# The end of a group in a state-space mixer, laid into four steps of the next group

**Profiler page.** The page is one execution under the profiler, slowest core; times in us unless marked ns, Lnnn a source line. Parts: engine busy times, 40 slices in busy tenths (PEclk is TensorE's granted clock), DMA queues, the critical chain, the costliest instruction groups (busy, mean ns, idle before and its releaser), DMA issues.

```text
span 2220.8 us, 40025 instructions
## 1 busy us (share of the span) xinstructions
PE 1929.8 (87%) x12079; PEld 1542.3 (69%) x12083; DVE 1646.0 (74%) x3846; ACT 1395.3 (63%) x3599; POOL 974.0 (44%) x1025
## 2 busy tenths in 40 slices
PE   5898888866994679999899998999989998799995
PEld 5565555646672558888778887788877886577772
DVE  4667677765345779999899998999989997754444
ACT  1455455541341568888877888788887886245550
POOL 0121212221672115555456665566654766187550
PEclk8898999885997889999999999999999999899998
DMA  4158585769234034444334544345434452745547
GB/s 131 45 182 323 184 318 215 284 244 404 91 103 163 10 115 156 151 150 150 122 131 152 169 168 139 129 162 173 167 124 134 159 170 72 216 142 176 159 147 279
DMA packets 143440, 372.59 MB, mean 168 GB/s; under 512 B 22112, under 2 KB 67552, under 8 KB 140928
## 3 DMA queue, kind: packets, MB, share of 16 engines
q1 hardware_dynamic: 128016, 328.36, 42.7%
q0 software_dynamic: 15216, 41.67, 5.5%
HBM read 232.68 MB, written 137.27 MB: 167 GB/s over the span
## 4 chain that ended last, share of the span: by engine, by line
PE 57%; DVE 14%; DMA 7%; ACT 7%; SPq 5%; POOL 5%; issue 3%; POOLq 1%; DVEq 0%; ACTq 0%
PE bank L2167 12%; PE bank L2223 7%; PE bank L2604 5%; PE bank L2195 5%; DMA out_weights_normed<-w_out 4%; DVE cv L2334 4%; PE bank L2216 3%; PE bank L2208 3%; PE bank L1093 3%; PE bank L2641 2%; ACT l_mat L2258 2%; PE bank L2181 2%; PE bank L1122 2%; POOL w_lo L867 2%; PE bank L2190 1%
## 5 line engine op out<-in xcount | busy, mean ns | idle before, releaser
L2167 PE MATMUL bank<-h_hi,wi 128*128 128x512 f32 x1024 | 404.7, 436 | 1.3 <-ACTq L151 1.3
L2258 ACT ACTIVATE l_mat<-l_mat,cum_tok 128x128 f32<-128x128 f32 x1024 | 315.1, 424 | 0.0
L2334 DVE SCALAR_TENSOR_TENSOR cv<-bank,cw,cv 128x511 f32<-128x511 f32 (+2 forms) x384 | 287.3, 748 | 32.1 <-ACT cv L2264 13.5
L2387 POOL TENSOR_TENSOR xdec<-xdt,dec_tok 128x384 f32<-128x384 f32 x128 | 107.9, 843 | 387.2 <-DVE xdt L2324 353.9
L2402 POOL TENSOR_TENSOR yg<-yd,sgt 128x512 f32<-128x512 f32 x128 | 227.2, 1775 | 45.6 <-DVE yd L2341 45.6
L2223 PE MATMUL bank<-wo,yg 128*128 128x256 f32 x1024 | 242.4, 380 | 1.5 <-POOL yg L2402 1.5
L2167 PEld LDWEIGHTS bank<-h_hi,wi 128*128 128x128 f32 x1024 | 196.2, 192 | 62.5 <-issue 23.9
L2167 PE MATMUL bank<-h_lo,wi 128*128 128x512 f32 x512 | 204.0, 398 | 0.0
L2223 PEld LDWEIGHTS bank<-wo,yg 128*128 128x128 f32 x1024 | 184.8, 190 | 21.9 <-POOL yg L2402 1.9
L2395 POOL TENSOR_TENSOR gates<-gates,sq 128x512 f32<-128x512 f32 x128 | 164.2, 1282 | 71.9 <-ACT sq L2275 71.8
L2249 ACT ACTIVATE y_off<-bank,e_tok 128x64 f32<-128x64 f32 x768 | 170.8, 323 | 7.9 <-PE bank L2216 7.6
(11 more groups left out here) (416 smaller groups left out, 4544.1 us busy)
## 6 DMA issues: line engine op xcount, KB each, us to landing
sorted_rows<-blank SPq DMA_DIRECT2D x16, 4644.0 KB, 31.8
wi<-in_weights_split SPq DMA_DIRECT2D x128, 512.0 KB, 3.8
l_mat<-running_sums SPq DMA_DIRECT2D x128, 512.0 KB, 4.9
experts_got<-chosen_rows SPq DMA_DIRECT2D x32, 512.0 KB, 8.7
wo<-out_weights_normed SPq DMA_DIRECT2D x128, 128.0 KB, 2.0
experts_xt<-sorted_rows SPq DMA_DIRECT2D x127, 129.0 KB, 2.3
w_raw<-in_wi SPq DMA_DIRECT2D x32, 256.0 KB, 2.6
in_weights_split<-w_hi SPq DMA_DIRECT2D x32, 256.0 KB, 2.9
```

The costliest lines, as they stand in the source:

```text
L2167: mm = e.matmul(dst[:, :], l, r[:, k, tok], start=(n == 0), stop=(n == 3 * KD - 1))
L2258: last = e.activation(part, part, ACT.Relu, bias=cum_tok[:, c, hh, bass.ds(w.g, 1)], scale=-1.0)
L2334: e.scalar_tensor_tensor(out=cv[:, w.two, n:SEQ], in0=PSX[w.two][:, 0:SEQ - n], scalar=cw[:, bass.ds(w.f, 1), TAPS - 1 - n], in1=cv[:, w.t ...
```

**Timings so far.**

| | us |
|---|---|
| median of 3 runs | 2222.38 (2221.57 to 2225.27) |
| the profiled execution, its own time | 2222.63 |
| span of its profile | 2220.8 |
| TensorE busy | 1929.8 (87%) |
| VectorE busy | 1646.0 (74%) |
| ScalarE busy | 1395.3 (63%) |
| GpSimd busy | 974.0 (44%) |

**Reference program.**

```python
def ssm_forward(input_states, ...):                  # per group b of 512 tokens
    proj = input_states @ in_proj_w.T
    gate, hBC, dt = jnp.split(proj, [INTER, INTER + CONV_DIM], axis=-1)
    ...                                              # causal convolution, silu, chunked scan -> y
    y = y.reshape(b, s, INTER)                       # INTER = 4096
    yg = y * jax.nn.silu(gate)
    var = jnp.mean(yg * yg, axis=-1, keepdims=True)
    yn = norm_w * (yg * jax.lax.rsqrt(var + EPS))
    return yn @ out_proj_w.T                         # back to 256 columns
...
x = x + ga * ssm_forward(h, ...)
h = _layernorm(x, axis=-1) * (1 + cb) + sb
x = x + gb * experts(h, ...)                         # routing: top 6 of 32 experts, needs x of the line above
```

**Modification.** For the first three groups the end is no longer between two steps but inside the next four steps of the following group; the fourth group's end stays as it was. In the first of these steps ScalarE copies the banks out, the first output product of the new group waits for the copies and opens each bank by itself (`start=True` at its first tile), so that the product of zeros is gone; TensorE sums the squares into free columns of bank 5, and GpSimd multiplies the copied sums by the gate. In the second ScalarE takes the mean out of PSUM and VectorE adds epsilon; in the third ScalarE takes the root and VectorE its reciprocal; in the fourth VectorE multiplies by it and adds to x, one operation of 256 columns for each of the four token tiles. Routing and scatter begin four steps later, and the scatter puts two rows' worth in each of its first eight steps instead of four.

```diff
-    s_x_in, c_tanh, c_read = sem("x_in"), sem("condition_tanh"), sem("condition_ready")
+    s_x_in, c_tanh, c_read = sem("x_in"), sem("condition_tanh_then_tail_mean"), sem("condition_ready_then_sums_gated")
...
+    t_mean, MEAN_FROM = sem("condition_tanh_then_tail_mean"), 1
+    s_gated, GATED_FROM = sem("condition_ready_then_sums_gated"), KD
...
@@ -2072,20 +2074,27 @@
             self.loaded_i = 16 * (b * (FT // U) + (f // U if first else it + f // U) + 1)
             self.loaded_o = 16 * (b * (FT // 2) + (f // 2 if first else it * 2 + f // 2) + 1)
             self.end = first and f == FT - 1
+            self.leads = first and f == 0
             self.begun = first and b == 0 and f < U
 
-    ROUTED = 3
+    ROUTED, TAILED = 3, 4
 
     def nothing(at):
         pass
 
-    def mixer_stream(en, step, between, piece, scatter=None):
+    def no_tail(en, r, s, at):
+        pass
+
+    def mixer_stream(en, step, between, piece, scatter=None, tail_piece=no_tail):
 
         def run(b, it, u, route=nothing):
             step(en, [Tile(b, it, u, back) for back in range(BACK + 1)], route)
 
         def routing(r, s):
             return lambda at: piece(en, r, s, at)
+
+        def tailing(r, s):
+            return lambda at: tail_piece(en, r, s, at)
 
         for b in range(GROUPS + 1):
             for u in range(U):
@@ -2097,16 +2106,18 @@
             if b == GROUPS:
                 break
             if b:
-                for it in range(1, 1 + ROUTED):
+                for u in range(TAILED):
+                    run(b, 1, u, tailing(b - 1, u))
+                for it in range(2, 2 + ROUTED):
                     for u in range(U):
-                        run(b, it, u, routing(b - 1, (it - 1) * U + u))
-            first = 1 + (ROUTED if b else 0)
+                        run(b, it, u, routing(b - 1, (it - 2) * U + u))
+            first = 1 + (1 + ROUTED if b else 0)
             if scatter and b:
                 for it in range(first, FT // U):
                     for u in range(U):
                         run(b, it, u)
                         n = (it - first) * U + u
-                        for m in range(n + min(n, U), n + 1 + min(n + 1, U)):
+                        for m in range(n + min(n, 2 * U), n + 1 + min(n + 1, 2 * U)):
                             scatter(en, b - 1, m)
             else:
                 for it in range(first, FT // U):
@@ -2219,22 +2230,30 @@
         if w.live:
             e.wait_ge(s_yg, done(w.g))
             e.wait_ge(s_wo[w.two], w.loaded_o)
+            begins_group = w.leads and w.b > 0
+            if begins_group:
+                e.wait_ge(s_evac, 2 * w.b)
             for i in range(TT):
                 mm = e.matmul(token_major((bank[0], bank[1]), i), yg[:, w.two, i * P:(i + 1) * P], wo[:, w.two, :],
-                              start=False, stop=w.end, skip_group_check=True)
+                              start=begins_group and i % 2 == 0, stop=w.end, skip_group_check=True)
             mm.then_inc(s_o, 1)
 
-    def mixer_pe_between(t, b):
-        e = t.e
-        e.wait_ge(s_evac, 2 * (b + 1))
+    squares_of = PO[:, 3 * P:3 * P + TT]
+
+    def squares_pe(e, b, dst):
         e.wait_ge(s_acc, done(b * FT + FT - 1))
         for i in range(TT):
-            mm = e.matmul(bank[0][:, i:i + 1], sq_sum[:, b % 2, i * P:(i + 1) * P], ones_c[:, :], start=True, stop=True)
+            mm = e.matmul(dst[:, i:i + 1], sq_sum[:, b % 2, i * P:(i + 1) * P], ones_c[:, :], start=True, stop=True)
         mm.then_inc(s_ones, 1)
-        if b + 1 < GROUPS:
-            e.wait_ge(t_var, b + 1)
-            for o in range(KD):
-                e.matmul(bank[o][:, :], zero_b[:, :], zero_r[:, :], start=True, stop=False, skip_group_check=True)
+
+    def mixer_pe_between(t, b):
+        if b + 1 == GROUPS:
+            t.e.wait_ge(s_evac, 2 * (b + 1))
+            squares_pe(t.e, b, bank[0])
+
+    def tail_pe(t, r, s, at):
+        if (s, at) == (0, "p"):
+            squares_pe(t.e, r, squares_of)
 
     def mixer_act_step(a, tiles, route):
         e = a.e
@@ -2284,8 +2303,7 @@
             e.wait_ge(s_sg, done(w.g - 1))
             e.activation(thg[:, :], PSZ[:, :], ACT.Tanh, scale=0.5).then_inc(s_thz, 1)
 
-    def mixer_act_between(a, b):
-        e = a.e
+    def sums_out_act(e, b):
         e.wait_ge(s_o, done(b * FT + FT - 1))
         if b:
             e.wait_ge(s_tailed, b)
@@ -2293,9 +2311,26 @@
         for o in range(KD):
             e.activation(total[:, 2 * o:2 * o + 2, :], bank[o][:, :].rearrange("p (i d) -> p i d", i=2),
                          ACT.Copy).then_inc(s_evac, 1)
+
+    def tail_root_act(e, b):
         e.wait_ge(t_var, b + 1)
         e.activation(rs[:, 1, 0:TT], rs[:, 0, 0:TT], ACT.Sqrt).then_inc(t_root, 1)
         e.activation(warm[:, 0:1], ones_c[:, :], ACT.Exp)
+
+    def mixer_act_between(a, b):
+        if b + 1 == GROUPS:
+            sums_out_act(a.e, b)
+            tail_root_act(a.e, b)
+
+    def tail_act(a, r, s, at):
+        e = a.e
+        if (s, at) == (0, "m"):
+            sums_out_act(e, r)
+        if (s, at) == (1, "a"):
+            e.wait_ge(s_ones, r + 1)
+            e.activation(rs[:, 0, 0:TT], squares_of, ACT.Copy, scale=1.0 / (4 * INNER)).then_inc(t_mean, 1)
+        if (s, at) == (2, "m"):
+            tail_root_act(e, r)
 
     def mixer_dve_step(v, tiles, route):
         e = v.e
@@ -2361,7 +2396,30 @@
                           g_mat[:, w.b, :, :].rearrange("p c l -> p (c l)").unsqueeze(1).broadcast_to([P, 2, SEQ]),
                           ALU.mult).then_inc(s_m, 1)
 
+    def tail_dve_piece(v, r, s, at):
+        e = v.e
+        if (s, at) == (1, "z"):
+            e.wait_ge(t_mean, MEAN_FROM + r + 1)
+            e.tensor_scalar(rs[:, 0, 0:TT], rs[:, 0, 0:TT], EPS, None, ALU.add).then_inc(t_var, 1)
+        if (s, at) == (2, "z"):
+            e.wait_ge(t_root, r + 1)
+            rsqrt_dve(v, TT)
+            v.step(e.tensor_scalar(rnorm[:, :], rs[:, 2, 0:TT], 0.5, None, ALU.mult))
+        if s == 3:
+            if at == "a":
+                e.wait_ge(s_gated, GATED_FROM + r + 1)
+            for i in ((0, 1), (2, 3))[at == "z"]:
+                rows = x[:, r * TT + i, :]
+                v.own.add(e.scalar_tensor_tensor(out=rows, in0=total[:, i, :], scalar=rnorm[:, i:i + 1], in1=rows,
+                                                 op0=ALU.mult, op1=ALU.add))
+            if at == "z":
+                e.wait_ge(s_dve, v.own.now())
+                e.drain().then_inc(s_tailed, 1)
+                e.wait_ge(s_tailed, r + 1)
+
     def mixer_dve_between(v, b):
+        if b + 1 < GROUPS:
+            return
         e = v.e
         e.wait_ge(s_ones, b + 1)
         e.tensor_scalar(rs[:, 0, 0:TT], bank[0][:, 0:TT], 1.0 / (4 * INNER), EPS, ALU.mult,
@@ -2410,12 +2468,17 @@
             e.memset(sq_sum[:, (b + 1) % 2, :], 0.0).then_inc(s_zeroed, 1)
             e.wait_ge(s_zeroed, b + 2)
 
+    def tail_pool(q, r, s, at):
+        if (s, at) == (0, "z"):
+            q.e.wait_ge(s_evac, 2 * (r + 1))
+            q.e.tensor_tensor(total, total, gates[:, 2, r:r + 1, :].broadcast_to([P, TT, D]), ALU.mult).then_inc(s_gated, 1)
+
     def mixer_pe(t):
         for s in (s_x, s_z, s_t, s_ss, s_off, s_y, s_o):
             t.e.drain().then_inc(s, BACK)
         start_pe(t.e)
         t.together()
-        mixer_stream(t, mixer_pe_step, mixer_pe_between, route_pe)
+        mixer_stream(t, mixer_pe_step, mixer_pe_between, route_pe, None, tail_pe)
         t.together()
 
     def mixer_act(a):
...
-        mixer_stream(q, mixer_pool_step, mixer_pool_between, route_pool, route_scatter)
+        mixer_stream(q, mixer_pool_step, mixer_pool_between, route_pool, route_scatter, tail_pool)
```

More of the change, by code:

```diff
@@ L2425, in mixer_act @@
         a.together()
-        mixer_stream(a, mixer_act_step, mixer_act_between, route_act)
+        mixer_stream(a, mixer_act_step, mixer_act_between, route_act, None, tail_act)
         a.together()
@@ L2434, in mixer_dve @@
         v.e.drain().then_inc(g_masked, 1)
-        mixer_stream(v, mixer_dve_step, mixer_dve_between, route_dve)
+        mixer_stream(v, mixer_dve_step, mixer_dve_between, route_dve, None, tail_dve_piece)
         v.together()
```

**Estimate beforehand.** Steps bound by TensorE and its chain with VectorE; at three ends 1, about 0, 2, 1.5 and 3.5 us come back, 8 instead of 11.6, winning 3.6 each, 11 in all: 2211 us, range 2202 to 2218.

**Outcome.** About level: a run takes 0.31% more time than it did.

| | before | changed |
|---|---|---|
| median of 17 runs | 2222.38 us | 2228.68 us |
| ratio to before | | 1.0031 (95% interval 1.0019 to 1.0042) |
| the profiled execution, its own time | 2222.63 | 2233.69 |
| span of its profile | 2220.8 | 2231.9 |
| mixer, from the first to the last of its 128 products L2360 / L2395 (one a step) | 1059.92 | 1066.39 |

The kernel is slower by 0.3%. In the profiled executions the mixer takes 6.5 us more, about the 6.3 us between the medians. (The two spans differ by 11.1 us.

What follows compares the result with a forecast made beforehand.

Steps and rivals of the forecast that it cites:

- the group's end cost 11.6 us over plain steps: Kernel before, end of a group: three steps of 17.53, 10.20 and 7.48 us, 35.2 us, 11.6 over three plain steps.
- the change takes away no VectorE work to speak of: Root, scale, add and routing statistics remain on VectorE: about 3.3 us for the end, 4.2 for the routing's first two steps.
- spreads the work over slack: At three ends, TensorE's standstill goes and work fills slack in following steps: 8 us instead of 11.6, 3.6 won each.
- The slack of 0.65 us on VectorE and 0.9 us on ScalarE: Steady mixer steps of 7.86 us: VectorE busy 7.2 us and ScalarE 6.9 us a step, the remainder taken as slack.
- About 2 us in the third tail step: Third step holding the end: about 2 us come back, as the root brings two 1.28 us table loads ahead of the tanh.
- Next to nothing in the second tail step: Second step holding the end: next to nothing of the saved time was to come back.
- About 1 us in the first: First step holding the end: about 1 us comes back for the squares on TensorE.
- 1.5 us for the products of the fourth: Fourth step holding the end: 1.5 us come back for four products of 0.42 us or more on VectorE.
- 3.5 us for the routing's first two steps: Routing's first two steps, no longer hidden in the gap at the group's end: some 3.5 us come back.
- the time could end on the other side: If ScalarE's two load pairs and GpSimd's product each stall a full step: 5 us more per end, 2226 us; slower, chance 0.06.

**Why the kernel became slower and not faster.**

The main cause: two square roots go with each group's end, the mixer's own and that of the routing behind it, and each makes ScalarE load its tables twice (2.9 us for a pair of loads with the root). In the kernel before both pairs stood in the standstill, the step of 17.5 us in which the pipeline waited for the group's end, and there the loads held up nobody: without the one pair the mixer was 0.1 us shorter, without the other 0.02 us. The change lays both into full steps, ahead of the tanh that VectorE waits for. There the pair of the end's root costs 15.4 us over the three ends and the routing's pair 7.6 us (each taken out alone, from a mixer of 1066.4 us; both together were not tried). Without the first the changed kernel is faster than before, 2205.7 us, ratio 0.992, mixer 1051.0 us against 1059.9. Without the second it is about as fast as before: 2217.6 us, ratio 0.998, mixer 1058.8 us; a ratio here can be off by 0.2% through what lies outside the mixer. With both it is slower, 2228.7 us, ratio 1.003.

Point by point, as the forecast of 2211 us had it (tail steps are the four steps that now hold the end):

- That the group's end cost 11.6 us over plain steps: right (12.2 to 13.4 us over the first four steps, with TensorE idle for 5.8 to 6.4 us in the first).
- That the change takes away no VectorE work to speak of: nearly; it takes away 1.1 us at each end, which GpSimd's product of 2.39 us takes over.
- That it "spreads the work over slack", so that 8 us are left at each end: this step failed. The five steps that the forecast added up took 12.3 to 12.6 us over plain ones, more than there was to win. The slack of 0.65 us on VectorE and 0.9 us on ScalarE is that of a whole step, and what was laid into a step is 2.9 us in one piece, in the middle of ScalarE's order, with VectorE behind it.
- About 2 us in the third tail step, for the two table loads: the term that was furthest off, 4.3 us. VectorE waited 2.03 us for the tanh, lost 0.67 us more in the product behind it, which collided with a late sum of squares on GpSimd, and then did its own six small operations and two products: 12.10 us instead of the 9.8 forecast. Without this pair of loads the step took 9.43 us.
- Next to nothing in the second tail step: 1.5 us. GpSimd's product of 2.39 us held up a product of VectorE from 1.22 to 2.84 us. With that GpSimd product cut to one element the step took 0.6 us less and the mixer no less (1067.0 us against 1066.4), because TensorE was behind by the products for the squares.
- About 1 us in the first, for the squares on TensorE: 0.6 us, and on VectorE. ScalarE's copies of the two banks (1.1 us) made its square late, and GpSimd's sum of squares then ran beside a product of VectorE, which took 1.28 us instead of 0.69.
- 1.5 us for the products of the fourth: 1.1 us (0.88 of products and 0.21 of wait; two of the four products fell into the interval before).
- 3.5 us for the routing's first two steps: 4.8 to 5.1 us. With the routing moved alone and the end left as it was, the mixer took 10.9 us more than before and the kernel 2232.9 us. By the mixers the spread end itself wins back 4.4 us; the ratios to the kernel before, 1.0041 and 1.0031, do not part the two.
- That the time could end on the other side if the two pairs of loads and GpSimd's product each stall a step, with 2226 us: that is what happened with the loads, and it had been given a chance of 6%.

So the five steps explain why nothing was won. That the kernel is slower than before lies, in the profiled executions, in TensorE's clock, for which the forecast had no term. (The granted clock is the share of the full 2.4 GHz that TensorE had in a stretch, as a mean; the rows below give a stretch, its length, the busy us of PE, PEld, DVE, ACT and POOL, the granted clock, the DMA share and GB/s. A stretch goes from one step's first product on VectorE to the next.) Two places show it, both at the second and third end and with the same work on either side. Counted from the stretch with the routing's statistics:

- The third and fourth stretch took 7.49 and 8.38 us before, and 8.06 and 9.25 us with the change, the third at a granted clock of 0.79 instead of 1.00. At the first end the changed kernel had 7.48 and 8.39 us. Its third stretch there:

```profile
1128.70:1136.18 7.48, 7.25 (x54) 6.31 (x55) 7.29 (x15) 3.66 (x12) 3.87 (x3) 1.00 0.22 70
```

- The ninth to the fourteenth stretch took 1.7 us longer with the change, at a granted clock of 0.83 in the ninth and 0.78 in the thirteenth, both 1.00 before. The kernel before had the same at its first end only. The thirteenth, in the first and second group of the kernel before and in the second of the changed one:

```profile
1181.98:1189.79 7.81, 7.58 (x48) 6.48 (x49) 7.07 (x14) 3.40 (x10) 3.86 (x3) 0.78 0.19 73
1456.31:1463.47 7.16, 6.93 (x51) 6.08 (x52) 6.98 (x14) 4.14 (x13) 3.88 (x3) 1.00 0.27 88
1494.87:1502.71 7.84, 7.61 (x48) 6.58 (x49) 7.07 (x15) 3.39 (x10) 3.86 (x3) 0.78 0.23 72
```

Together that is 6.4 us of the 6.5. As far as these single executions show, it goes with the loads in full steps: in the two traces that have both pairs in full steps (the changed kernel, and it without GpSimd's product), the first drop stands at five of six ends and the second at five of six; in the three with end and routing where they were (the kernel before, and it without either pair of loads), the first at none of nine and the second at three. With either pair of loads gone from the changed kernel the first is at no end, and the second whole at the first end only. With the routing moved alone, so that only its own pair lies in a full step, the first is at all three ends and the second at one. So the worth of a pair given above holds a share of clock: of the routing's 7.6 us only 3.3 lie in the steps of its root. Whether the clock falls because of the longer waits behind the roots is argued and not shown, since the same wait is followed by either clock (below).

**What to carry to other kernels.**

Before a pause is filled or spread, list what every engine does in it: work of other engines hides there at no cost, and it goes somewhere when the pause goes. Slack counts for a piece of work only if the piece fits between its neighbours on its own engine; 2.9 us of table loads do not fit into 0.9 us a step, whatever the mean says. Here a root that needs no change of tables, or both roots behind one pair of loads, would have had to come first; neither was tried.

**What the hardware showed that was not expected.**

- The same wait of TensorE is followed by a lower clock in one group and not in another of the same kernel. In the kernel before it stood still for 1.88 us ahead of the transposes in the first and in the second group:

```profile
1182.21 0.63 PE L2181 MATMUL bank<-ident,xc 128*128 128x128 f32 x4 [1.88 <-DVE st L2312]
...
1456.54 0.63 PE L2181 MATMUL bank<-ident,xc 128*128 128x128 f32 x4 [1.88 <-DVE st L2312]
```

After the first the step had a mean granted clock of 0.78, so a part of it ran at the lower level of 1.2 GHz, and it and the next took 7.81 and 8.68 us; after the second it ran on at the full 2.4 GHz, and they took 7.16 and 7.80: 1.5 us for the same work.

- In the changed kernel TensorE waited 4.1 us there behind the end's root, 1.3 to 1.5 in the next step and 2.7 to 2.9 behind the routing's root; in the kernel before 4.2 to 5.0 us in the standstill and up to 2.5 us in the later steps of the routing.
- The worths of two pieces overlap: the routing's first four steps fell by 0.8 to 2.9 us an end when only the loads of the end's root, in the step ahead of them, were taken out.
- A collision of VectorE and GpSimd of 1.6 us (2.84 against 1.22) was worth 0.6 us in its step and nothing in the mixer.
